# Four mixers and four expert stages on one core: weight copies moved into a mixer, GpSimd's splits reordered, last additions reordered

## The chip, the cores and the metric

The kernel runs on one NeuronCore of a Trainium2 chip. The metric is the device time of one execution in microseconds (us), the median of several executions. A profiled execution of the same program gives the trace that is read here.

## What is computed

The input x has shape 8 x 64 x 16 x 16. Four layers follow each other. Each layer first adds a mixer of the channel-normalised x, then turns x into 2048 tokens of 64 features and adds an expert stage of the layer-normalised tokens. All arithmetic is float32.

```
x = x + mixer_l(layernorm_channels(x))
t = tokens(x)
t = t + experts_l(layernorm(t)); x = image(t)
```

- Mixer 0 is a linear attention over depthwise and pointwise convolutions of q, k and v.
- Mixer 1, the graph mixer, computes the cosines of all pairs of 2048 tokens and normalises each token by a sum of exponentials.
- Mixer 2, the conditional mixer, is a bottleneck of a 1x1, a 3x3 and a 1x1 convolution. The weights of the first two are mixed from four sets for each image, by routing weights that come from pooled sums through a sigmoid.
- Mixer 3 binarises the image and applies a 3x3 convolution.
- The expert stages compute every expert for every token and weigh the result by the top two gates. Stages 0, 2 and 3 have 16 experts and the form `(silu(x w1) * (x w2)) w3`. Stage 1 has 8 experts and the form `gelu(x W1 + b1) W2 + b2`.

## The kernel before

x is kept in `X`, 128 partitions (two groups of four images times 64 channels) by 1024 columns, worked on in two chunks (`ch`) of 512 columns. Every engine has its own program, and semaphores tie them together; nothing reorders work at run time.

**Precision.** Products run in a 32-bit form with fewer mantissa bits, so each float32 operand is kept as a rounded part and a remainder. For expert weights ScalarE rounds (`round_up` L497 and `round_down` L513) and GpSimd subtracts (`split_up` L520 into `w_lo`, `split_down` L526 into `dn`). For hidden values ScalarE rounds (L738, `hid_hi`) and GpSimd subtracts (L770, `hid_lo`).

**An expert stage** walks over pairs: one expert, one chunk of tokens, two halves. The pairs of one step are pipelined over TensorE (first product L573 in stage 1, L560 and L563 in the others), ScalarE (activation L727 or L730), VectorE (L909 writes `hid`), ScalarE (L738), GpSimd (L770) and TensorE (second product, L604). `down(p)` on TensorE waits for the remainder of its half; L612 is the last expert's second product, which needs no remainder. From the fifth pair on, the weighing factors of a pair, 512 KB spread to all partitions, come by DMA from `shares` in DRAM through a ring of four buffers (`shares_sync`, L470). `shares_sync` of stage l also issues the loads of the weights of stage l + 1 between the ring's copies (`ffn_load_one`, L447 and L450): ten loads of 256 KB for a stage of 16 experts, half of that for stage 1. GpSimd's `split_down` frees the weight buffer and so lets the next load start (`w_split`).

**The end of a stage** is `residual` on VectorE: the two 64-row parts of the accumulated banks 6 and 7 are added to `X`, L919 twice and then L924 twice for each chunk. The next normalisation (`ln_center` L346 to `ln_vector` L400 and L406) starts from `X`.

**GpSimd's order** around the mixers is written in its program: in mixer 0 the splits of stage 0 as soon as ScalarE has rounded; before the conditional mixer one `split_up`, then, after the semaphore `pooled`, the other `split_up`, the `split_down` and the splits of the second half of the weights. `cond_gpsimd` runs ahead of stage 1: it waits for five small loads (`mats2_loaded`), makes eightfold copies of three small matrices (L1739 and L1740) and masks, and ends with `w3pad` (L1748) after stage 1's gates. `binary_gpsimd` clears `WB_hi` and `WB_lo` and, after stage 2's gates, computes `WB_lo` (L1908).

**The conditional mixer** is a chain through VectorE, TensorE and ScalarE: pooled sums (L1842), routing product, sigmoid, batch-norm constants (L1848 to L1854, four values each), mixing (L1860 to L1867, `wpad`), first convolution (L1786), ReLU, second routing with `pm2` (L1871) and `t2rep` (L1873), mixing of the 3x3 weights (L1880, L1882 three times, `w2bd` L1885), second convolution (L1798), third (L1804). `keep_warm` (L536) puts TensorE products of no use between them; `WARM_COND` says how many.

**SP's order** is `shares_sync(0)`, `graph_sync` (the copies into and out of the graph mixer's token layout), `cond_sync` (24 small loads), `shares_sync(1)`, and so on.

Of the kernel before, what the change touches and what calls it, by code (L numbers as in the profile page):

```python
# [27 lines left out]
P = 128  # L28
J = B // 2
# [45 lines left out]
WARM_COND, WARM_BIN = (10, 8, 12), 12  # L75
# [9 lines left out]
def build(nc, x, L0_conv_qkv_w, L0_conv_qkv_b, L0_conv_dw3_w, L0_conv_dw3_b, L0_conv_pw3_w, L0_conv_pw3_b,  # L85
# [14 lines left out]
    with ExitStack() as ctx:  # L100
# [133 lines left out]
        r1_n, ew1_n, ew2_n = take(C, C), take(C, C), take(W2C * 9, C)  # L234
        r2_n, w3_n = take(W2C, C), take(W2C, C)
        r2_rep, w3_rep = (take(P, C).rearrange("p (b n) -> p b n", b=B) for _ in range(2))
        ew2_rep = take(9 * P, C).rearrange("p (t b n) -> p t b n", t=9, b=B)
# [158 lines left out]
        def ln_vector(dve, k):  # L396
# [12 lines left out]
            if k and k % 2 == 0:  # L409
                scaled(0)  # L410
                inverse(1)
            else:
                inverse(1)
                scaled(0)
# [40 lines left out]
        def shares_sync(sp, l):  # L455
# [5 lines left out]
            per = 2 * len(up_w[l + 1]) + 1 if l < 3 else 1  # L461
            loads, done = PARTS[l + 1] * per if l < 3 else 0, 0
# [403 lines left out]
        def ffn_vector(dve, l):  # L866
# [46 lines left out]
            def residual(ch):  # L913

                cols = slice(ch * CH, (ch + 1) * CH)
                for half in range(2):
# [4 lines left out]
                for half in range(2):  # L921
# [3 lines left out]
                        .then_inc(S("x_updated"), 1)  # L925

# [555 lines left out]
        def graph_sync(sp):  # L1482
            z_load(sp, 0)
            z_store(sp, 0)
# [199 lines left out]
        def cond_sync(sp):  # L1684
# [6 lines left out]
            for dst, src in ((r2_n, L2_conv_r2_W), (w3_n, L2_conv_w3),  # L1691
                             (ew2_n, L2_conv_ew2.rearrange("e (o n) -> (e o) n", n=W2C * 9)),
# [15 lines left out]
        def cond_gpsimd(pool):  # L1708
# [28 lines left out]
            pool.wait_ge(S("mats2_loaded"), 16 * 5)  # L1737
            for dst, src in ((r2_rep, r2_n), (w3_rep, w3_n)):
                nc.gpsimd.tensor_copy(dst, src.unsqueeze(1).broadcast_to([C, B, W2C])).then_inc(S("rep_done"), 1)  # L1739
            nc.gpsimd.tensor_copy(ew2_rep, ew2_n.rearrange("p (i t) -> p t i", t=9).unsqueeze(2).broadcast_to([C, 9, B, W2C]))\  # L1740
                .then_inc(S("rep_done"), 1)
# [3 lines left out]
            band(mask3, [[-W2C, J], [-W2C * J, 2]], W2C)  # L1745
            pool.wait_ge(S("w2_placed"), 1)
            pool.wait_ge(S("disp_done"), 2)
# [3 lines left out]
        def cond_turn(pe):  # L1751
# [5 lines left out]
            pe.wait_ge(S("rep_done"), 3)  # L1757
            nc.tensor.transpose(ps[:, 6, C:2 * C], r2_rep.rearrange("p b n -> p (b n)"), I64)
            nc.tensor.transpose(ps[:, 6, 3 * C:4 * C], w3_rep.rearrange("p b n -> p (b n)"), I64)
            for t in range(9):  # L1760
                at = t * C if t < 8 else 4 * C
                mm = nc.tensor.transpose(ps[:, 7 if t < 8 else 6, at:at + C], ew2_rep[:, t].rearrange("p b n -> p (b n)"), I64)
# [391 lines left out]
```

## Time and profile before

| | us |
|---|---|
| median of 3 executions | 662.38 (662.19 to 662.86) |
| profiled execution, its own time | 667.88 |
| its span in the trace | 666.3 |
| TensorE busy | 597.4 (90%) |
| VectorE busy | 492.7 (74%) |
| ScalarE busy | 410.0 (62%) |
| GpSimd busy | 349.5 (52%) |

Times in the trace count from the start of the span. By the trace, mixer 0 lasts to about 133 us, stage 0 to 247, the graph mixer to 308, stage 1 to 377, the conditional mixer to 416, stage 2 to 531, mixer 3 to 548 and stage 3 to the end.

### The profile page before, as it was taken

The numbers are of one execution on the slowest core, as the hardware profiler recorded it, in microseconds if no ns is written. First come the engines' busy times: TensorE is split into PE (matmuls) and PEld (weight loads), VectorE is DVE, ScalarE is ACT, GpSimd is POOL, SyncE is SP. The second block draws the span as 40 slices with busy tenths as digits, with TensorE's granted clock in tenths as the row PEclk, the third lists the DMA queues.
The fourth block names the chain that finished last, engine by engine and source line by source line (L and its number), as shares of the span: only waits on it lengthen the run. The fifth ranks groups of instructions, "written<-read, shape, count | busy, mean of one in ns | idle before, by whom it ended". The sixth has DMA issues, their size and how long they took to land. (4 is left out here: it accounts for less than half of the span.)

```text
span 666.3 us, 10424 instructions
## 1 busy us (share of the span) xinstructions
PE 597.4 (90%) x3123; PEld 443.7 (67%) x3123; DVE 492.7 (74%) x853; ACT 410.0 (62%) x800; POOL 349.5 (52%) x326
## 2 busy tenths in 40 slices
PE   7899999889999992889987867999999998999995
PEld 5577777467786761577653555777868666778674
DVE  3899995378889862795754464788898737888986
ACT  2769652356776762674786621767767735677673
POOL 4200023307897970102597324079979750799794
PEclk9899999999999996799899777799999999999999
DMA  2400004005976602002299300058988000677561
GB/s 43 82 1 1 2 1 80 0 1 149 233 197 162 188 11 33 0 2 46 46 231 208 61 1 0 1 141 224 243 205 223 16 1 0 162 189 190 164 186 35
DMA packets 56235, 62.64 MB, mean 94 GB/s; under 512 B 15800, under 2 KB 31296, under 8 KB 56192
## 3 DMA queue, kind: packets, MB, share of 16 engines
q1 hardware_dynamic: 55312, 61.31, 38.5%
q10 hardware_dynamic: 880, 0.79, 0.6%
q8 instruction: 24, 0.39, 0.2%
q14 instruction: 19, 0.16, 0.1%
HBM read 59.98 MB, written 1.05 MB: 92 GB/s over the span
## 5 line engine op out<-in xcount | busy, mean ns | idle before, releaser
L770 POOL TENSOR_TENSOR hid_lo<-area,hid_hi 128x512 fp32r<-128x512 f32 x216 | 275.0, 1297 | 85.7 <-ACT hid_hi L738 80.1
L730 ACT ACTIVATE ps<-ps 128x512 f32<-128x512 f32 x168 | 98.4, 586 | 64.0 <-DVE area L909 36.1
L909 DVE TENSOR_TENSOR area<-ps,area 128x512 f32<-128x512 f32 x192 | 123.2, 682 | 19.6 <-DMA area<-shares 12.3
L738 ACT ACTIVATE hid_hi<-area 128x512 fp32r<-128x512 f32 x216 | 134.6, 623 | 0.5 <-PE ps L604 0.2
L897 DVE TENSOR_TENSOR area<-ps,area 128x512 f32<-128x512 f32 x168 | 108.2, 686 | 27.2 <-PE ps L563 23.4
L560 PE MATMUL ps<-x,w_hi 128*128 128x512 f32 x384 | 125.8, 404 | 2.5 <-ACT ps L730 2.1
L563 PE MATMUL ps<-x,w_lo 128*128 128x512 f32 x384 | 122.0, 399 | 0.0
L604 PE MATMUL ps<-hid_hi,dn 128*128 128x512 f32 x216 | 92.3, 427 | 5.5 <-POOL hid_lo L770 5.5
L560 PEld LDWEIGHTS ps<-x,w_hi 128*128 128x128 f32 x384 | 72.8, 190 | 26.3 <-ACT ps L730 5.4
L604 PE MATMUL ps<-hid_lo,dn 128*128 128x512 f32 x216 | 85.8, 397 | 0.0
L563 PEld LDWEIGHTS ps<-x,w_lo 128*128 128x128 f32 x384 | 73.0, 190 | 16.9
L520 POOL TENSOR_TENSOR w_lo<-raw_up,w_hi 128x1024 fp32r<-128x1024 f32 x9 | 25.7, 2868 | 110.3 <-ACT w_hi L497 90.0
L1404 DVE SCALAR_TENSOR_TENSOR area<-area 128x544 f32<-128x544 f32 x88 | 61.8, 781 | 1.1 <-ACT area L1043 1.1
L604 PEld LDWEIGHTS ps<-hid_hi,dn 128*128 128x128 f32 x216 | 40.9, 189 | 28.4 <-POOL hid_lo L770 13.7
L604 PEld LDWEIGHTS ps<-hid_lo,dn 128*128 128x128 f32 x216 | 40.9, 190 | 9.1 <-issue 1.9
L536 PE MATMUL ps<-warm 128*128 128x512 f32 x117 | 34.4, 447 | 0.0
L536 PEld LDWEIGHTS ps<-warm 128*128 128x128 f32 x117 | 25.0, 219 | 5.8 <-issue 0.3
L346 PE MATMUL ps<-X,center 128*128 128x512 f32 x32 | 19.9, 721 | 7.7 <-DVE X L924 1.7
L369 ACT ACTIVATE sq<-ps 128x512 f32<-128x512 f32 x16 | 9.6, 597 | 26.5 <-PE ps L346 26.4
L406 DVE TENSOR_TENSOR xn<-ps,xc 128x512 f32<-128x512 f32 x16 | 11.1, 692 | 17.6 <-PE ps L359 11.4
L888 DVE TENSOR_TENSOR area<-ps,area 128x512 f32<-128x512 f32 x32 | 20.7, 683 | 3.3 <-PE ps L588 2.0
L727 ACT ACTIVATE ps<-ps,b1T 128x512 f32<-128x512 f32 x24 | 15.8, 660 | 9.9 <-DVE area L909 9.4
(331 smaller groups left out, 946.2 us busy)
## 6 DMA issues: line engine op xcount, KB each, us to landing
area<-shares SPq DMA_DIRECT2D x96, 512.0 KB, 5.3
raw_up<-in_L_ffn_w SPq DMA_DIRECT2D x16, 256.0 KB, 6.5
area<-in_L_ffn_w SPq DMA_DIRECT2D x10, 256.0 KB, 7.9
raw_dn<-in_L_ffn_w SPq DMA_DIRECT2D x4, 256.0 KB, 5.9
shares<-area SPq DMA_DIRECT2D x4, 128.0 KB, 2.3
raw_up<-in_L_ffn_W SPq DMA_DIRECT2D x2, 256.0 KB, 7.1
out<-X SPq DMA_DIRECT2D x2, 256.0 KB, 3.3
X<-in_x SPq DMA_DIRECT2D x1, 256.0 KB, 3.9
```

What stands on the lines that cost most here:

```text
L520: nc.gpsimd.tensor_tensor(w_lo[:, es, k, :], raw_of(l, n)[0][:, :, k, :], w_hi[:, es, k, :].bitcast(F32), ALU.subtract)
L536: nc.tensor.matmul(ps[:, bank, :], warm[:, 0:P], warm[:], start=True, stop=True)
L560: nc.tensor.matmul(ps[:, 2 * k + half, :], w_hi[:, e, k, :], x2[:, cols[half]], start=True, stop=False)
L563: nc.tensor.matmul(ps[:, 2 * k + half, :], w_lo[:, e, k, :], x2[:, cols[half]], start=False, stop=True).then_inc(S("h2_done") if k else S( ...
L604: mm = nc.tensor.matmul(ps[:, 6 + half, :], dn[:, e], part[:, u % NB, :], start=(e == 0 and part is hid_hi and not gelu), stop=(e == E - 1 ...
L730: nc.scalar.activation(act_s[:, c % 2, :] if early else ps[:, 4 + c % 2, :], ps[:, c % 2, :], ACT.Silu)\
L738: nc.scalar.activation(hid_hi[:, c % NB, :], hid[:, c % NB, :], ACT.Copy).then_inc(S("hid_hi"), 1)
L770: nc.gpsimd.tensor_tensor(hid_lo[:, c % NB, :], hid[:, c % NB, :], hid_hi[:, c % NB, :].bitcast(F32), ALU.subtract).then_inc(S("hid_lo"), 1)
L888: nc.vector.tensor_tensor(hid[:, c % NB, :], ps[:, 4 + c % 2, :], gated[:, c % NB, :], ALU.mult)\
L897: nc.vector.tensor_tensor(gated[:, c % NB, :], ps[:, 2 + c % 2, :], ring[:, c // 2 % RING, c % 2, :], ALU.mult)\
L909: nc.vector.tensor_tensor(hid[:, c % NB, :], ps[:, 4 + c % 2, :], ring[:, c // 2 % RING, c % 2, :] if gelu else gated[:, c % NB, :], ALU.m ...
L1404: ins = nc.vector.scalar_tensor_tensor(o, src, par[:, t, w:w + 1], o, ALU.mult, ALU.add)
```

## The change

- `shares_sync` loads the next stage's weights in stages 0 and 2 alone. Stage 2's weights are loaded by `graph_sync`, on SP, after the graph mixer's token layout has been loaded and before its result is stored.
- The eightfold copies of the three small matrices are no longer made by GpSimd: the loads of `cond_sync` write each matrix eight times, and the transposes read the taps of `ew2_rep` with a step of nine.
- GpSimd's program gets new waits and a new order: in mixer 0 the splits wait for `vkm_done` of 4; `w3pad` moves from the start of stage 1 to behind the first `split_up` of stage 2; the next splits wait for `wpad_done` and for `w2bd_done`; the computation of `WB_lo` moves from the start of stage 2 to mixer 3.
- The pooled sums of the conditional mixer are made in two halves, the first inside the normalisation.
- `residual` of the second chunk adds in straight order: both additions of the first half, then both of the second.
- `WARM_COND` goes from (10, 8, 12) to (10, 6, 8).

```diff
-WARM_COND, WARM_BIN = (10, 8, 12), 12
+WARM_COND, WARM_BIN = (10, 6, 8), 12
@@ ln_vector
             if k and k % 2 == 0:
                 scaled(0)
+                if k == 4:
+                    dve.wait_ge(S("ln_done"), 2 * 4 + 1)
+                    nc.vector.tensor_reduce(sums1[:, 0:2], xn[:, 0:CH].rearrange("p (j s) -> p j s", s=SP), AX, ALU.add)\
+                        .then_inc(S("sums1"), 1)
                 inverse(1)
@@ shares_sync
-            per = 2 * len(up_w[l + 1]) + 1 if l < 3 else 1
-            loads, done = PARTS[l + 1] * per if l < 3 else 0, 0
+            ahead = l in (0, 2)
+            per = 2 * len(up_w[l + 1]) + 1 if ahead else 1
+            loads, done = PARTS[l + 1] * per if ahead else 0, 0
@@ residual
+                first(0)
+                if ch:
+                    second(0)
+                    first(1)
+                else:
+                    first(1)
+                    second(0)
+                second(1)
@@ graph_sync
             z_load(sp, 0)
+            sp.wait_ge(S("z_loaded"), 16 * B)
+            ffn_load(sp, 2)
             z_store(sp, 0)
@@ cond_sync
-            for dst, src in ((r2_n, L2_conv_r2_W), (w3_n, L2_conv_w3),
-                             (ew2_n, L2_conv_ew2.rearrange("e (o n) -> (e o) n", n=W2C * 9)),
+            for dst, src in ((r2_rep, L2_conv_r2_W.unsqueeze(1).broadcast_to([C, B, W2C])),
+                             (w3_rep, L2_conv_w3.unsqueeze(1).broadcast_to([C, B, W2C])),
+                             (ew2_rep, L2_conv_ew2.rearrange("e (o n) -> (e o) n", n=W2C * 9).unsqueeze(1)
+                              .broadcast_to([C, B, W2C * 9])),
@@ cond_gpsimd
-            pool.wait_ge(S("mats2_loaded"), 16 * 5)
-            for dst, src in ((r2_rep, r2_n), (w3_rep, w3_n)):
-                nc.gpsimd.tensor_copy(dst, src.unsqueeze(1).broadcast_to([C, B, W2C])).then_inc(S("rep_done"), 1)
-            nc.gpsimd.tensor_copy(ew2_rep, ew2_n.rearrange("p (i t) -> p t i", t=9).unsqueeze(2).broadcast_to([C, 9, B, W2C]))\
-                .then_inc(S("rep_done"), 1)
...
+        def cond_gpsimd_pad(pool):
             pool.wait_ge(S("w2_placed"), 1)
-            pool.wait_ge(S("disp_done"), 2)
@@ cond_turn
-            pe.wait_ge(S("rep_done"), 3)
...
+            taps = ew2_rep.rearrange("p b (n t) -> p t (b n)", t=9)
@@ cond_vector
-            nc.vector.tensor_reduce(sums1, xn[:].rearrange("p (j s) -> p j s", j=J), AX, ALU.add).then_inc(S("sums1"), 1)
-            dve.wait_ge(S("sums1"), 1)
+            nc.vector.tensor_reduce(sums1[:, 2:J], xn[:, CH:].rearrange("p (j s) -> p j s", s=SP), AX, ALU.add).then_inc(S("sums1"), 1)
+            dve.wait_ge(S("sums1"), 2)
@@ binary_gpsimd
+        def binary_gpsimd_low(pool):
             pool.wait_ge(S("wb_hi"), 1)
-            pool.wait_ge(S("disp_done"), 3)
@@ block.gpsimd
             bias_gpsimd(pool)
+            pool.wait_ge(S("vkm_done"), J)
             for n in range(2):
                 split_up(pool, 0, n, (0, 1))
...
             split_up(pool, 2, 0, (0,))
-            pool.wait_ge(S("pooled"), 2)
+            cond_gpsimd_pad(pool)
+            pool.wait_ge(S("wpad_done"), 1)
             split_up(pool, 2, 0, (1,))
             split_down(pool, 2, 0)
+            pool.wait_ge(S("w2bd_done"), 1)
             split_up(pool, 2, 1, (0, 1))
             split_down(pool, 2, 1)
             binary_gpsimd(pool)
...
             split_up(pool, 3, 0, (0,))
+            binary_gpsimd_low(pool)
             pool.wait_ge(S("xb_done"), 2)
```

## Rows read from the trace of the kernel before

**Rows 1.** Busy time by stretch: graph mixer, middle of stage 1 (clock, DMA share, GB/s last).

```profile
280.00:300.00 20.00, 17.32 (x93) 13.96 (x91) 19.12 (x48) 15.91 (x31) 0.00 (x0) 1.00 0.00 2
340.00:366.00 26.00, 19.99 (x68) 11.35 (x68) 13.19 (x20) 19.81 (x36) 21.89 (x18) 1.00 1.07 209
```

**Rows 2.** Stage 1, GpSimd's remainders (L770) alone: stretch, length, busy, clock, DMA.

```profile
326.50:371.00 44.50, 37.67 (x30) 0.95 0.97 202
```

**Rows 3.** Timeline of stage 1, VectorE and GpSimd: start, length, instruction, [idle before, releaser].

```profile
338.61 1.29 DVE L909 TENSOR_TENSOR area<-ps,area 128x512 f32<-128x512 f32 x2 [3.20 <-DMA area<-shares]
...
340.68 12.53 POOL L770 TENSOR_TENSOR hid_lo<-area,hid_hi 128x512 fp32r<-128x512 f32 x10 [1.50 <-ACT hid_hi L738]
```

**Rows 4.** Timeline of stage 1, SP's queue: the first load of stage 2's weights.

```profile
335.85 0.69 SPq L447 DMA_DIRECT2D raw_up<-in_L_ffn_w  x1
```

**Rows 5.** Busy time by stretch: three stretches at the lower clock.

```profile
366.70:373.10 6.40, 5.32 (x9) 2.67 (x9) 2.28 (x4) 5.88 (x8) 4.24 (x3) 0.50 0.89 149
387.00:393.60 6.60, 5.24 (x13) 4.22 (x14) 3.67 (x6) 0.00 (x0) 0.99 (x1) 0.50 0.01 2
404.50:410.60 6.10, 5.94 (x14) 4.77 (x15) 0.11 (x1) 0.00 (x0) 3.24 (x3) 0.50 0.00 0
```

**Rows 6.** Timeline of the conditional mixer, VectorE.

```profile
382.74 1.22 DVE L1842 TENSOR_REDUCE area<-xn 128x4 f32<-128x1024 f32 x1
...
384.60 2.19 DVE L1850 TENSOR_TENSOR area<-area 128x4 f32<-128x4 f32 x1
386.83 1.19 DVE L1852 TENSOR_TENSOR area<-area 128x4 f32<-128x4 f32 x1
...
397.94 3.21 DVE L1882 SCALAR_TENSOR_TENSOR area<-area 128x144 f32<-128x144 f32 x3
401.19 3.42 DVE L1885 TENSOR_TENSOR area<-area 128x1152 f32<-128x1152 f32 x1
```

**Rows 7.** Timeline of the conditional mixer, GpSimd.

```profile
384.44 2.34 POOL L520 TENSOR_TENSOR w_lo<-raw_up,w_hi 128x1024 fp32r<-128x1024 f32 x1 [10.71 <-DVE area L1846]
...
398.50 4.90 POOL L520 TENSOR_TENSOR w_lo<-area,w_hi 128x1024 fp32r<-128x1024 f32 x2 [10.50 <-ACT w_hi L497]
```

**Rows 8.** Timeline of the conditional mixer, TensorE.

```profile
388.92 3.78 PE L536 MATMUL ps<-warm 128*128 128x512 f32 x8
392.50 2.52 PE L1786 MATMUL ps<-xn,area 128*128 128x256 f32 x8
...
404.66 7.18 PE L1798 MATMUL ps<-area 128*128 128x256 f32 x18 [2.87 <-DVE area L1885]
```

**Rows 9.** Timeline, VectorE: like instructions elsewhere, with GpSimd idle.

```profile
290.58 1.35 DVE L1636 TENSOR_TENSOR area<-area 128x1152 f32<-128x1152 f32 x1
...
428.08 0.42 DVE L835 SCALAR_TENSOR_TENSOR gating<-gating,rank 128x256 f32<-128x256 f32 x1
```

**Rows 10.** Timeline, VectorE: the end of stage 2.

```profile
528.85 0.68 DVE L919 TENSOR_TENSOR X<-ps,X 64x512 f32<-64x512 f32 x1 [0.64 <-PE ps L612]
529.57 1.42 DVE L924 TENSOR_TENSOR X<-ps,X 64x512 f32<-64x512 f32 x2
```

**Rows 11.** Timeline of stages 1 and 2 at their starts: TensorE, VectorE, GpSimd.

```profile
319.09 2.76 PE L536 MATMUL ps<-warm 128*128 128x512 f32 x6
...
313.77 2.85 DVE L805 TENSOR_TENSOR x<-xn,x 64x512 fp32r<-64x512 f32 x2
...
422.69 1.41 DVE L805 TENSOR_TENSOR x<-xn,x 64x512 fp32r<-64x512 f32 x2
...
431.56 3.25 POOL L1908 TENSOR_TENSOR WB_lo<-area,WB_hi 64x576 fp32r<-64x576 f32 x2 [23.83 <-DVE disp L859]
```

**Rows 12.** The page's DMA issues: KB each, median us to landing.

```profile
raw_up<-in_L_ffn_w SPq DMA_DIRECT2D x16, 256.0 KB, 6.5
```

**Rows 13.** Timeline of mixer 0: VectorE's fourth `vkm`, GpSimd's first splits.

```profile
53.64 0.24 DVE L1363 TENSOR_SCALAR sq<-headmask,ps 128x16 f32<-128x16 f32 x1
...
95.56 9.23 POOL L520 TENSOR_TENSOR w_lo<-raw_up,w_hi 128x1024 fp32r<-128x1024 f32 x2 [70.67 <-ACT w_hi L497]
```

More of the change, by code:

```diff
@@ L233, in build @@
         used[0] = 2 * CH + 2 * NB * CH
-        r1_n, ew1_n, ew2_n = take(C, C), take(C, C), take(W2C * 9, C)
-        r2_n, w3_n = take(W2C, C), take(W2C, C)
+        r1_n, ew1_n = take(C, C), take(C, C)
         r2_rep, w3_rep = (take(P, C).rearrange("p (b n) -> p b n", b=B) for _ in range(2))
-        ew2_rep = take(9 * P, C).rearrange("p (t b n) -> p t b n", t=9, b=B)
+        ew2_rep = take(9 * P, C).rearrange("p (b n) -> p b n", b=B)
         r1T, r2T, ew1T, w3T = (take(C) for _ in range(4))
@@ L915, in residual, with first @@
                 cols = slice(ch * CH, (ch + 1) * CH)
-                for half in range(2):
+                def first(half):
                     rows = slice(64 * half, 64 * half + 64)
@@ L920, in residual, with second @@
                         .then_inc(S("x_half"), 1)
-                for half in range(2):
+                def second(half):
                     rows = slice(64 * half, 64 * half + 64)
@@ L1756, in cond_turn @@
             turn(6, 2 * C, ew1_n)
-            pe.wait_ge(S("rep_done"), 3)
             nc.tensor.transpose(ps[:, 6, C:2 * C], r2_rep.rearrange("p b n -> p (b n)"), I64)
             nc.tensor.transpose(ps[:, 6, 3 * C:4 * C], w3_rep.rearrange("p b n -> p (b n)"), I64)
+            taps = ew2_rep.rearrange("p b (n t) -> p t (b n)", t=9)
             for t in range(9):
                 at = t * C if t < 8 else 4 * C
-                mm = nc.tensor.transpose(ps[:, 7 if t < 8 else 6, at:at + C], ew2_rep[:, t].rearrange("p b n -> p (b n)"), I64)
+                mm = nc.tensor.transpose(ps[:, 7 if t < 8 else 6, at:at + C], taps[:, t, :], I64)
             mm.then_inc(S("w2_turned"), 1)
```

## The prediction

> **What bounds the kernel now.** I read the page's busy shares first: TensorE works in 90% of the span, so most of the stages with 16 experts are its own, and a change that leaves their products alone can win only where TensorE waits or runs at its lower clock. The table by stretch comes next. In the graph mixer the DMA engines stand idle at full clock, while in the middle of stage 1 they are full (share 1.07, 209 GB/s) and TensorE has work in 20.0 of 26.0 us only [rows 1]. The view of one line's instructions shows who is slow there: GpSimd makes 30 remainders in 37.67 us, 1.26 us each, within 44.5 us, so it stood idle for 6.83 us of a stage that it could have filled [rows 2]. It works without a pause for ten in a row (12.53 us), after an idle 1.50 us that goes back to VectorE's wait of 3.20 us for a ring copy [rows 3]. In stage 1 two products and a remainder for each half make GpSimd the pace, and the ring's copies interrupt it. Last I read the timelines of the conditional mixer. It is a chain of short steps, and two of VectorE's sequences in it take far longer than their sizes explain: 2.19 and 1.19 us for four columns, and 6.63 us for L1882 and L1885 [rows 6]. Each stands exactly beside GpSimd's splits [rows 7].
>
> **The weight loads.** Ten loads of 256 KB leave stage 1. In the graph mixer they need some 13 us at 209 GB/s (2.6 MB), and behind them on SP's queue stands only the store of the mixer's result, at the end of its 60 us: cost nothing. They wait for the split that frees the buffer, which stands early in GpSimd's program there. If that cover were gone, they would delay the store by what is left of the 13 us. In stage 1 the ring's 512 KB for each pair need 2.5 us at the measured 209 GB/s, GpSimd's own pace; without the loads GpSimd should run through. The idle before 340.68 I leave, since the first load was issued at 335.85 [rows 4], and the copy that VectorE awaited was by then on its way. That leaves 6.83 - 1.50 = 5.33 us; the middle additions of `residual` keep a little. I take **5.2 us**, between 4.0 (if those additions still stop GpSimd for over a microsecond) and 6.8 (if the first idle goes too).
>
> **The clock at the end of stage 1.** From 366.7 to 373.1 TensorE ran at 0.50 of its clock, 1.2 GHz, with 5.32 us of work in it [rows 5], after a stretch in which it had mostly waited for remainders. At full clock half of that, 2.6 us, would go. The last pairs still have gaps at GpSimd's pace, so I take **1.1**, between 0 and 2.6.
>
> **The straight order of the last additions.** Both L924 follow the last L919 now, 1.42 us for two [rows 10]; the first of them fits in the idle 0.64 us ahead of the last L919, which it delays by under 0.1. That is 0.6 us at the end of each of four stages, where the next normalisation or the final store waits: **2.4 us**, between 1.4 and 2.6.
>
> **Pooled sums.** 1.22 us for 1024 columns become 0.61 behind the normalisation [rows 6]; the first half stands ahead of a reciprocal and delays that by up to 0.3. I take **0.35**, 0 to 0.6.
>
> **Batch-norm constants.** With GpSimd's split behind `wpad_done`, L1850 and L1852 take at most 0.42 us each, what 256 columns take [rows 9], in place of 2.19 + 1.19: 2.5 to 3.4 us. I take **2.9**. All of it is on the chain, as the routing product waits for VectorE.
>
> **Fewer warm products.** L1786 starts as the eight end, 392.7; two cost 0.95 us [rows 8]. VectorE's weights come 2.9 us earlier, so six are over before them: **0.9**, 0 to 0.95. The shorter third set (eight for twelve) ends within the chain of the 3x3 weights, so it gives nothing of its own.
>
> **The 3x3 weights.** L1882 three times and L1885 cost 6.63 us [rows 6]. Free of GpSimd they cost at most 3 x 0.42 + 1.35 = 2.61 [rows 9], and 144 columns less than 256: I take **4.2**, 4.0 to 4.4. Against it, the splits that now start at `wpad_done` run beside `pm2` and `t2rep`, as a split lasts 2.34 [rows 7]: both steps come 2 to 4 us after it, by when one and a half are done. I take a loss of **0.4**, 0 to 3.6. The second half's splits, two of L520 (4.90) and one of L526, now lie beside the second convolution, 7.18 us, in which VectorE has nothing to do; what waits for the memsets behind them, `binary_place`, stands beside stage 2's gates, at 428 us [rows 9], 20 us later.
>
> **The clock in the mixer.** L1786 took 2.52 us and L1798 7.18, both mostly at 0.50 [rows 5, 8]; before each TensorE had waited, 2.87 us before L1798 [rows 8]. Full clock would give 1.26 and 3.6. The first wait nearly vanishes with the constants; I take **0.9** and **1.6**, from 0 to those ends.
>
> **Moved with it.** `WB_lo` leaves the start of stage 2, where it takes 3.25 us beside VectorE's L805; at the start of stage 1, beside GpSimd's copies, L805 took 2.85 us for two against 1.41 at the start of stage 2 [rows 11]. TensorE's products follow soon after, so of 1.4 I take **0.3**, 0 to 1.4. At the start of stage 1 the same 1.4 us give nothing: TensorE's products and warm products there last to 321.85 [rows 11], whatever VectorE does. The replicas by DMA are new: three loads of 512 runs, issued right behind the graph mixer (308 us). The nearest row is `raw_up`, 512 runs of 512 bytes, 6.5 us to landing [rows 12]; so by about 316.5, at most 1.5 us after TensorE wants them. I take a loss of **0.3**, 0 to 1.5. `w3pad` now stands beside the normalisation and `WB_lo` in mixer 3 beside another: 0.3 each, **0.6**, 0 to 3.0 (one 1.4, one 1.6).
>
> The Trainium skill, in "DMA: Bandwidth & Descriptors", section "Specifications", says that runs under 512 bytes make the DMA engines read, modify and write; two of these loads have runs of 64 bytes. No run here shows its price, and the sum goes by the row above.
>
> **Mixer 0.** The new wait there does nothing: `vkm_done` counts four for each of three rounds, so 4 is reached with the row at 53.64, and GpSimd's splits start only at 95.56, released by ScalarE [rows 13]. Cost and gain nothing.
>
> **The sum.** 5.2 + 1.1 + 2.4 + 0.35 + 2.9 + 0.9 + 4.2 + 0.9 + 1.6 + 0.3 = 19.85, less 0.4 + 0.3 + 0.6 = 1.3, gives 18.55 us. The profiled execution's 667.88 becomes 649.3. It stands 5.50 above the median of 662.38, and I carry that over: **643.8**. With every bound at its bad end the gain would be about 4, at its good end 27.
>
> **Rivals.**
> - *The ring alone fills the DMA engines in stage 1.* For it: VectorE waited 3.20 us at 338.61, when hardly a weight load was on its way [rows 3, 4]. Against it: ten remainders without a pause while ring and loads together moved some 209 GB/s [rows 1, 3]. Then 1.5 of the 5.2 us come: 647.5. Chance 0.13.
> - *The clock does not come back anywhere*: TensorE still waits in the same places, with fewer warm products to bridge them. 3.6 us less: 647.4. Chance 0.17. *It comes back everywhere*: 3.9 more, 639.9. Chance 0.12.
> - *The lock only moves.* L1850 ended as GpSimd's split did (386.79 against 386.78 [rows 6, 7]): VectorE waits for a whole instruction of GpSimd. If `pm2`, `t2rep` and the normalisation's small steps each meet a split or `w3pad`, the losses rise from 1.0 to about 5.7: 648.5. Chance 0.09. This is the rule in the Trainium skill, "SBUF — State Buffer", section "SBUF: two separate sides": whichever of the two starts first holds the shared ports for its whole instruction, and VectorE's copies and scalar steps in their fast modes need them too. By that rule single-operand steps are no safer than L1850.
> - *Slower:* the replicas land so late that stage 1 starts late; TensorE stands in order before its turns, and everything behind. It decides once they land 20 us after what I took, at about 336; at 341 the time is 667. `raw_up`'s 6.5 us speaks against it. Chance 0.02.
> - *Mixer 0's wait does act*, and takes the splits (9.23 us) from VectorE's path: a further microsecond, 643; it is inside the forecast.
>
> **How the numbers follow.** The forecast's own case, 641 to 646, has 0.45; the rivals above 0.13, 0.17, 0.12, 0.09 and 0.02; 0.02 are left for no change at all. 643.8 is the likeliest case. A range from 638 to 651 takes in the forecast and all rivals but the slower one and the tails of the others, and leaves out some 0.15. About 0.2% (1.3 us) is what a measurement of this kernel can tell from no change. Faster by more: 0.95; within: 0.02; slower: 0.03.
>
> **What would show it.** In the changed kernel's profile L909 should wait for the ring once, at the start of stage 1, and L770's 30 there should span 39 to 41 us. L1850 and L1852 should take about 0.2 us each, L1882 and L1885 together under 2.7. The clock of L1798 tells the clock step: 3.6 to 4.5 us is back, 7 is not. `pm2` or `t2rep` of over a microsecond shows the lock moved. The last L919 should stand behind an L924 at each end of a stage. The forecast is wrong if ring waits stay through stage 1, or if TensorE waits for the turns before stage 1.

## The result, and the profile after

The changed kernel took 645.96 us (median of four executions, 641.46 to 648.74) against 662.36 us for the kernel before (662.19 to 662.86): 16.4 us faster. The ratio given by the comparison is 0.9714, with a 95% interval of 0.9674 to 0.9755; it is not the quotient of the two medians, which is 0.9752 and lies inside the interval. The forecast was 643.8 us, a gain of 18.55.

Both traces are single executions: the changed kernel's is its fastest (641.46), that of the kernel before (667.88) is slower than its median. So I cut each span at the ends of the last writes of the residual `X` (in the timeline of VectorE, start plus length) and compare stage by stage. The first column holds the start of the program and mixer 0. The table has the two traces, a second trace of the changed kernel, and one of the kernel before with another start; the last two come from the experiments below.

| stretch, us | start + mixer 0 | stage 0 | graph | stage 1 | conditional mixer | stage 2 | mixer 3 | stage 3 |
|---|---|---|---|---|---|---|---|---|
| before | 134.03 | 113.23 | 60.85 | 68.91 | 39.75 | 114.22 | 17.87 | 113.49 |
| after | 129.18 | 112.50 | 61.22 | 59.87 | 28.63 | 113.55 | 17.88 | 113.00 |
| after, again | 132.61 | 112.51 | 61.46 | 62.94 | 28.97 | 113.70 | 17.88 | 113.12 |
| before, other start | 127.42 | 112.56 | 61.46 | 69.13 | 38.50 | 114.67 | 17.88 | 112.38 |

Behind mixer 0 the first two rows sum to 528.32 and 506.65 us, a gain of 21.7; with the third row the gain is 17.7. Two stages hold nearly all of it: stage 1 (6 to 9 us) and the conditional mixer (about 11). The start differs by 4.85 us between the first two rows, but that is not the change: the one edit there, the wait in mixer 0, leaves the stretch from the first mask of the second round to the end of the mixer as it was (33.84 us before, 33.86 after).

**Stage 1.** GpSimd's timeline (start, length, engine, line, tiles, count, in brackets the idle time before and what ended it), to be read against [rows 2, 3]:

```profile
321.12 25.11 POOL L774 TENSOR_TENSOR hid_lo<-area,hid_hi 128x512 fp32r<-128x512 f32 x20 [15.44 <-ACT hid_hi L742]
346.89 12.50 POOL L774 TENSOR_TENSOR hid_lo<-area,hid_hi 128x512 fp32r<-128x512 f32 x10 [0.67 <-PE ps L608]
```

The 30 remainders take 38.27 us where they took 44.47 (326.50 to 370.97): twenty in a row, 0.67 us idle, ten in a row. That is 6.2 of the 9.0 us; 2.7 more lie behind the last remainder (3.38 us to the end of the stage for 6.05). The waits of VectorE there (engine, line, releaser: total us, times, longest):

```profile
DVE area L913 <- DMA area<-shares: 2.8, 2, 1.7
```

Two waits for a ring copy are left, both early (1.71 us before 331.64 and 1.11 before 334.04); in the kernel before the same view has six of L909, 12.3 us in all. At the end of the stage the clock is full in this trace (stretch, length, busy time of TensorE, weight loads, VectorE, ScalarE and GpSimd, granted clock, DMA share, GB/s):

```profile
353.00:358.00 5.00, 3.62 (x13) 1.83 (x11) 2.77 (x4) 5.00 (x8) 5.00 (x5) 1.00 0.00 0
358.00:363.00 5.00, 4.96 (x22) 3.13 (x21) 2.95 (x6) 3.12 (x5) 4.73 (x4) 1.00 0.00 0
```

**The conditional mixer.** VectorE's timeline, which answers to [rows 6]:

```profile
368.61 0.69 DVE L1859 TENSOR_REDUCE area<-xn 128x2 f32<-128x512 f32 x1
...
369.94 0.16 DVE L1867 TENSOR_TENSOR area<-area 128x4 f32<-128x4 f32 x1
370.13 0.16 DVE L1869 TENSOR_TENSOR area<-area 128x4 f32<-128x4 f32 x1
...
376.76 0.90 DVE L1888 TENSOR_SCALAR area<-area 128x8 f32<-128x8 f32 x1 [2.78 <-ACT area L1836]
378.32 0.22 DVE L1890 COPY area<-area 64x128 f32<-64x128 f32 x1 [0.67 <-ACT area L1840]
...
379.61 1.18 DVE L1899 SCALAR_TENSOR_TENSOR area<-area 128x144 f32<-128x144 f32 x3
380.82 1.36 DVE L1902 TENSOR_TENSOR area<-area 128x1152 f32<-128x1152 f32 x1
```

GpSimd's, which answers to [rows 7]:

```profile
374.06 2.35 POOL L524 TENSOR_TENSOR w_lo<-raw_up,w_hi 128x1024 fp32r<-128x1024 f32 x1 [11.34 <-DVE area L1884]
376.37 1.26 POOL L530 TENSOR_TENSOR dn<-raw_dn,dn 128x512 fp32r<-128x512 f32 x1
382.26 4.75 POOL L524 TENSOR_TENSOR w_lo<-area,w_hi 128x1024 fp32r<-128x1024 f32 x2 [4.63 <-DVE area L1902]
```

and TensorE's, which answers to [rows 8]:

```profile
371.38 1.66 PE L540 MATMUL ps<-warm 128*128 128x512 f32 x6
374.04 1.99 PE L1803 MATMUL ps<-xn,area 128*128 128x256 f32 x8 [1.00 <-DVE area L1884]
...
378.91 3.68 PE L540 MATMUL ps<-warm 128*128 128x512 f32 x8
382.43 4.05 PE L1815 MATMUL ps<-area 128*128 128x256 f32 x18
```

The two batch-norm steps went from 2.19 and 1.19 us to 0.16 each, the 3x3 weights from 6.63 to 2.54. The route mask `pm2` (L1888) now takes 0.90 us and ends at 377.66, as GpSimd's L530 does at 377.63. The first convolution waits 1.00 us for VectorE behind its six warm products; the second starts when its eight warm products end (382.59), 0.4 us after its weights (382.18), and runs at full clock, 4.05 us for 7.18. In the kernel before the weights of the first convolution were ready at 391.50, by this row of VectorE's timeline, and the convolution started at 392.50 [rows 8]; here they are ready at 373.98 and it starts at 374.04.

```profile
390.81 0.69 DVE L1867 TENSOR_TENSOR area<-area 128x512 f32<-128x512 f32 x1
```

**The ends of the stages**, here of stage 2, against [rows 10]:

```profile
502.10 0.68 DVE L925 TENSOR_TENSOR X<-ps,X 64x512 f32<-64x512 f32 x1 [1.36 <-PE ps L616]
502.82 0.69 DVE L932 TENSOR_TENSOR X<-ps,X 64x512 f32<-64x512 f32 x1
503.54 0.69 DVE L925 TENSOR_TENSOR X<-ps,X 64x512 f32<-64x512 f32 x1
504.26 0.69 DVE L932 TENSOR_TENSOR X<-ps,X 64x512 f32<-64x512 f32 x1
```

From the first to the end of the last it is 2.85 us. Before it was 3.46 (527.53 to 530.99).

### The profile page after: what moved, and what is told of

It reads as the page before. It is cut to its first block and busy times, and to the rows that moved or that the text cites. A ratio compares the mean times of both kernels' runs of the same rounds, so it can differ in the third digit from the quotient of the medians.

```text
span 639.7 us, 10411 instructions
## 1 busy us (share of the span) xinstructions
PE 582.8 (91%) x3117; PEld 436.4 (68%) x3117; DVE 484.2 (76%) x854; ACT 408.7 (64%) x800; POOL 342.3 (54%) x323
## 5 line engine op out<-in xcount | busy, mean ns | idle before, releaser
L608 PE MATMUL ps<-hid_hi,dn 128*128 128x512 f32 x216 | 90.3, 418 | 4.4 <-POOL hid_lo L774 4.4
L524 POOL TENSOR_TENSOR w_lo<-raw_up,w_hi 128x1024 fp32r<-128x1024 f32 x9 | 25.8, 2872 | 105.3 <-ACT w_hi L501 87.3
L540 PE MATMUL ps<-warm 128*128 128x512 f32 x111 | 32.9, 449 | 0.0
L1586 ACT ACTIVATE area<-ps 128x2048 f32<-128x2048 f32 (+15 forms) x16 | 17.3, 1082 | 7.3 <-PE ps L1547 3.7
L345 PE MATMUL ps<-X,center 128*128 128x512 f32 x32 | 18.4, 679 | 3.9 <-DMA X<-in_x 1.8
```

The costliest lines, as they stand in the source:

```text
L524: nc.gpsimd.tensor_tensor(w_lo[:, es, k, :], raw_of(l, n)[0][:, :, k, :], w_hi[:, es, k, :].bitcast(F32), ALU.subtract)
L540: nc.tensor.matmul(ps[:, bank, :], warm[:, 0:P], warm[:], start=True, stop=True)
L608: mm = nc.tensor.matmul(ps[:, 6 + half, :], dn[:, e], part[:, u % NB, :], start=(e == 0 and part is hid_hi and not gelu), stop=(e == E - 1 ...
```

## The experiments

My theory was that of the forecast: stage 1 gains because the weight loads no longer compete with the ring, the conditional mixer because VectorE no longer meets GpSimd's splits, and each stage end 0.6 us by the order. Its rivals were that the ring alone fills the DMA engines, and that the clock, not the lock, decides the mixer. The first four ran on one chip, where the kernel before had a median of 663.84 us.

**The changed kernel again**, no edit.

> The changed kernel once more, nothing in it altered, to find out where its executions differ. Its four times so far lie from 641.46 to 648.74 us (median 645.96), the longer ones at a lower mean clock (0.957 against 0.964). Theory A: the difference lies in stretches that the change does not touch, above all the start of the program, where the kernel before ran TensorE at half its clock around 28 to 32 us and lost some 4 to 5 us against the changed kernel's trace; then a longer execution shows the first product of mixer 0 (behind the weight vectors) some 3 to 5 us later, and the conditional mixer as long as in the first trace, 28.6 us from the last addition of stage 1 to its own. Rival B: the fewer warm products leave the conditional mixer's clock to chance; then that mixer takes 31 to 36 us in a longer execution and the start is the same.

Measured: 646.71 us (641.58 to 649.40); ratio to before 0.973 (0.9683 to 0.9777). The kernel before itself ran from 660.68 to 668.30 on this chip, so the spread does not come with the change. The profiled execution (648.82) is the third row of the table: 3.4 us more in the start, 3.1 in stage 1, 0.3 in the conditional mixer. Theory A holds for the start, but it leaves out stage 1; rival B did not occur in this trace, though later ones show a part of it (below). The start, TensorE's timeline, the changed kernel's first trace and then this one:

```profile
6.32 3.78 PE L345 MATMUL ps<-X,center 128*128 128x512 f32 x4 [1.80 <-DMA X<-in_x]
9.89 2.03 PE L351 MATMUL ps<-meansel,sq 128*128 128x2 f32 x16
```

```profile
9.70 3.41 PE L351 MATMUL ps<-meansel,sq 128*128 128x2 f32 x16
```

The same 16 products take 2.03 us or 3.41, and those behind them up to 18.1 us likewise. That this is the clock is read from these lengths: the trace's record of the clock begins, at full clock, only at 10.3 us in the first trace and at 17.8 in the second. In stage 1, 1.5 us of the 3.1 lie ahead of the first remainder, where the granted clock is 0.50 from 321.60 to 325.00, and 1.7 behind the last one. The end of stage 1 in this second trace (stretch, as above):

```profile
361.50:366.50 5.00, 4.50 (x10) 2.36 (x10) 0.79 (x2) 4.48 (x5) 5.00 (x4) 0.66 0.00 0
```

Here the mean clock is 0.66, in the first trace it was 1.00. The same code fell to half clock for a part in one execution and not in the other. The Trainium skill, in "TensorE: Matmul & The Clock Gate", section "What's actually happening", says that the activity check runs freely and is not reset when a kernel starts, so the moment of a clock change differs between executions. These two traces agree, with 10.3 us in one and 17.8 in the other.

**The weight loads back in stage 1.**

```
-            ahead = l in (0, 2)
-            per = 2 * len(up_w[l + 1]) + 1 if ahead else 1
+            per = 2 * len(up_w[l + 1]) + 1 if l < 3 else 1
...
-            sp.wait_ge(S("z_loaded"), 16 * B)
-            ffn_load(sp, 2)
```

> Only the place of stage 2's weight loads is undone: they are issued in stage 1 again and no longer in the graph mixer. Theory: the ten loads and the ring together fill the DMA engines in stage 1; without them GpSimd runs through. Then stage 1, from the end of the graph mixer to its own last addition, goes from 59.9 us back to 66 to 67, GpSimd's 30 remainders span about 44.5 us instead of 38.3, and the time rises by 5 to 7.5 us. The graph mixer stays within 0.5 us of its length with the loads (61.2 us from the end of stage 0). Rival: the ring alone fills the DMA engines; then stage 1 grows by no more than 1.5 us and VectorE waits for ring copies in both kernels.

Measured: 652.96 us, 6.25 more than the changed kernel in the same comparison. Stage 1 takes 68.32 us, the remainders 44.62 (323.80 to 368.42). GpSimd's pauses are back in the second half of the stage:

```profile
351.54 2.54 POOL L773 TENSOR_TENSOR hid_lo<-area,hid_hi 128x512 fp32r<-128x512 f32 x2 [1.55 <-ACT hid_hi L741]
...
365.92 2.50 POOL L773 TENSOR_TENSOR hid_lo<-area,hid_hi 128x512 fp32r<-128x512 f32 x2 [2.30 <-ACT hid_hi L741]
```

and the view of waits shows what is behind ScalarE:

```profile
DVE area L912 <- DMA area<-shares: 13.8, 8, 3.5
```

13.8 us in eight waits for the ring, against 2.8 in two. The rival falls. The graph mixer takes 61.25 us here without the loads, against 61.22 and 61.46 with them, and in the first trace the last of them is issued at 263.62, 34 us before the store of the mixer's result (297.59): no cost is seen there.

**GpSimd's splits by the old conditions.**

```
-            pool.wait_ge(S("wpad_done"), 1)
+            pool.wait_ge(S("pooled"), 2)
...
-            pool.wait_ge(S("w2bd_done"), 1)
```

> GpSimd's splits in the conditional mixer start by the old conditions again (behind the pooled sums, and no wait for the 3x3 weights); all else as in the changed kernel. Theory: each of GpSimd's splits holds up VectorE's instructions that work on the same memory. Then the two batch-norm instructions take 2.2 and 1.2 us in place of 0.16 each, the four instructions of the 3x3 weights about 6.6 in place of 2.5, the second convolution's start comes 7 us later and it runs at half its clock again (7.2 us in place of 4.05), while the route mask (0.90 us beside a split) goes back to about 0.2. The mixer grows from 28.6 us to 36 to 39, the time by 7 to 10 us. Rival: the clock alone, kept up by other things, made the difference; then the mixer grows by less than 4 us and the instructions of VectorE stay short.

Measured: 655.53 us, 8.8 more; the conditional mixer takes 37.71. VectorE and GpSimd in its trace:

```profile
377.20 2.20 DVE L1867 TENSOR_TENSOR area<-area 128x4 f32<-128x4 f32 x1
379.43 1.18 DVE L1869 TENSOR_TENSOR area<-area 128x4 f32<-128x4 f32 x1
...
388.14 0.23 DVE L1888 TENSOR_SCALAR area<-area 128x8 f32<-128x8 f32 x1 [4.04 <-ACT area L1836]
...
390.33 3.22 DVE L1899 SCALAR_TENSOR_TENSOR area<-area 128x144 f32<-128x144 f32 x3
393.59 3.38 DVE L1902 TENSOR_TENSOR area<-area 128x1152 f32<-128x1152 f32 x1
```

```profile
377.03 2.34 POOL L524 TENSOR_TENSOR w_lo<-raw_up,w_hi 128x1024 fp32r<-128x1024 f32 x1 [8.70 <-DVE area L1863]
...
390.90 4.86 POOL L524 TENSOR_TENSOR w_lo<-area,w_hi 128x1024 fp32r<-128x1024 f32 x2 [10.30 <-ACT w_hi L501]
```

All the long durations of before are back, L1867 ends with L524 (379.40 and 379.37), and `pm2` is short again. Undoing these two waits is enough to bring them back. The second convolution took 5.81 us behind a wait of 4.04, partly at half clock, not 7.2.

**The old order of the last additions.**

```
                 first(0)
-                if ch:
-                    second(0)
-                    first(1)
-                else:
-                    first(1)
-                    second(0)
+                first(1)
+                second(0)
                 second(1)
```

> Only the order of the last additions of each stage is undone: both additions of the first kind ahead of both of the second. Theory: the end of every stage comes 0.6 us later, so the time rises by 2.4 us (1.4 to 2.6). Rival: the next normalisation's first half, or the start of the store, hides a part of it; then the next stage's first product or the end of the program comes no more than 0.3 us later at each of the four places, 1.2 us in all.

Measured: 650.29 us, 3.6 more. The end of stage 2:

```profile
508.07 0.68 DVE L925 TENSOR_TENSOR X<-ps,X 64x512 f32<-64x512 f32 x1 [1.36 <-PE ps L616]
509.39 0.68 DVE L925 TENSOR_TENSOR X<-ps,X 64x512 f32<-64x512 f32 x1 [0.64 <-PE ps L616]
510.10 1.42 DVE L932 TENSOR_TENSOR X<-ps,X 64x512 f32<-64x512 f32 x2
511.55 0.20 DVE L399 RECIPROCAL rstd<-sd 128x8 f32<-128x8 f32 x1
```

It is 3.45 us again for 2.85, and VectorE's next step of the normalisation starts 0.03 us behind it, 0.04 in the changed kernel: nothing hides the 0.6. Four times that is 2.4. The other 1.2 us of the median lie within the spread, and the two ratios' intervals overlap (0.9747 to 0.9839, and 0.9683 to 0.9777), so the 2.4 rest on the rows. Stage 2 is 2.4 us longer in this trace (115.92); its first 17 us ran at a mean clock of 0.70 against 0.80 in the changed kernel's first trace, so most of that is not the order.

**The wait in mixer 0 made to act.** The next four ran together (before: 664.03 us).

```
-            pool.wait_ge(S("vkm_done"), J)
+            pool.wait_ge(S("vkm_done"), 2 * J)
```

> The new wait in mixer 0 is raised from four to eight, so that GpSimd's splits begin only when VectorE's second round of key and value masks is done. Theory: at four the wait is over long before the splits and does nothing; the splits that run beside the second round stretch three of its four steps from 0.23 to 2.13, 2.18 and 1.10 us. At eight these go back to about 0.23 each, VectorE's round ends some 4 us earlier, and TensorE, which waits only about 1.0 to 1.5 us there in all, gains that: from the first mask of the second round to the end of mixer 0 it is 33.85 us now, 32.4 to 33.0 then, and the time falls by 0.8 to 1.5 us. Rival: GpSimd, started later, holds up something else (the normalisation behind the mixer, the first products of stage 0); then the masks are short but the mixer or stage 0 (112.5 us) grows by as much, and the time stays within 0.5 us or rises.

Measured: 647.36 us, ratio 0.9751 (0.9701 to 0.9800). The masks are short, all four like this first one; in the changed kernel the first two took 2.13 and 2.18 us, as the splits (90.65, two in 9.28 us) lay beside them:

```profile
100.31 0.23 DVE L1380 TENSOR_SCALAR sq<-headmask,ps 128x16 f32<-128x16 f32 x1
```

From the first mask (L1379, 100.11) to the end of mixer 0 (132.78) it is 32.67 us instead of 33.85, as expected: as changed the wait does nothing, raised to eight it is worth 1.2 us in that stretch. All traces bear this out: 32.53 to 32.67 us in the three with eight, 33.82 to 33.86 in the eleven without. The median does not show it.

**The old warm products.**

```
-WARM_COND, WARM_BIN = (10, 6, 8), 12
+WARM_COND, WARM_BIN = (10, 8, 12), 12
```

> Only the number of warm products in the conditional mixer is as in the kernel before: 10, 8, 12 in place of 10, 6, 8. Theory: the second set costs nothing, as TensorE now waits 1.00 us for VectorE behind six of them and two more are 0.43 to 0.5; the third set of twelve ends 0.9 to 1.8 us after the 3x3 weights, so the second convolution starts that much later and the mixer grows from 28.6 to 29.4 to 30.4. The clock of the second convolution does not change (4.05 to 4.6 us). Rival: the warm products that are now missing cost clock; then the mixer stays at 28.6 or becomes shorter, because the convolutions run faster than 1.99 and 4.05 us.

Measured: 648.57 us; the mixer takes 31.05, more than I expected.

```profile
377.07 2.11 PE L540 MATMUL ps<-warm 128*128 128x512 f32 x8
379.73 1.99 PE L1803 MATMUL ps<-xn,area 128*128 128x256 f32 x8 [0.55 <-DVE area L1884]
...
384.81 5.49 PE L540 MATMUL ps<-warm 128*128 128x512 f32 x12
390.09 4.48 PE L1815 MATMUL ps<-area 128*128 128x256 f32 x18
```

At full clock the second set costs nothing, since 0.55 us of waiting is left behind eight. The third is another matter: twelve take 5.49 us, all at half clock (0.50), and hold up the convolution until 390.09, though its weights end at 388.08 (386.72 + 1.36). But that is the clock as much as the number. In the trace of the experiment before, whose conditional mixer is that of the change, the third set runs at full clock:

```profile
384.96 2.09 PE L540 MATMUL ps<-warm 128*128 128x512 f32 x8
388.29 4.16 PE L1815 MATMUL ps<-area 128*128 128x256 f32 x18 [1.24 <-DVE area L1902]
```

Eight end at 387.05, 1.2 us ahead of the weights. Sets of six, eight and ten took 1.66, 2.09 and 2.57 us at full clock, so four more are about 0.9 us, and twelve would be over in time too (an estimate from these rows). The mixer is 2.1 to 2.4 us longer than in the changed kernel's two traces, but only 1.0 longer than in the trace of seven warm-up products below (30.05), where eight ran at half clock in the same place (3.78 us). What the shorter third set gives thus lies between nothing and some 2 us, by where half clock falls.

**The smaller split later.**

```
-            split_down(pool, 2, 0)
             pool.wait_ge(S("w2bd_done"), 1)
+            split_down(pool, 2, 0)
```

> The smaller split of the first half (1.26 us) is placed behind the wait for the 3x3 weights, so that GpSimd does not work when VectorE makes the route mask. Theory: in the changed kernel that split holds the mask up, 0.90 us in place of 0.23, and this lies on the mixer's path. Then the mask takes about 0.23, the route product waits 1.0 us in place of 1.68, and the mixer falls from 28.6 to 27.9 us; GpSimd's later split is hidden beside the second convolution. Rival: the third set of warm products ends last, not the 3x3 weights; then the mask is short, but the second convolution starts no earlier relative to that set, and the mixer stays within 0.2 us.

Measured: 648.45 us (ratio 0.9778, 0.9733 to 0.9823); the mixer takes 28.16 instead of 28.63.

```profile
381.39 0.23 DVE L1888 TENSOR_SCALAR area<-area 128x8 f32<-128x8 f32 x1 [2.78 <-ACT area L1836]
```

```profile
382.87 3.40 PE L540 MATMUL ps<-warm 128*128 128x512 f32 x8
386.20 4.41 PE L1815 MATMUL ps<-area 128*128 128x256 f32 x18
```

The mask falls from 0.90 to 0.23, so the split did hold it. From the start of the mask to that of the second convolution it is 4.81 us for 5.67. The mask gives 0.67 of that; the rest comes as the warm products, 3.40 us for 3.68, hold the convolution less far behind its weights (384.79 + 1.36 = 386.15). The convolution then takes 4.41 us for 4.05, which leaves the mixer 0.47. Again the median does not show it.

**More warm-up at the start.**

```
-WARM0, WARM_GRAPH, WARM_LN = 4, 24, 3
+WARM0, WARM_GRAPH, WARM_LN = 7, 24, 3
```

> Seven warm-up products at the start of the program in place of four, to fill the 1.6 to 1.8 us in which TensorE waits for the first input. Nothing of the change lies there: the question is where the executions differ. In the five traces of the changed kernel and its variants the first two products of the first normalisation run at full or at half clock by chance, and the first mask of mixer 0 or the end of mixer 0 differs by up to 3.7 us with it. Theory: with the wait filled the clock rises before the variance products (2.0 us in place of 3.4 for 16) in nearly every execution; the end of mixer 0 comes at 128 to 130 us, and the spread of the times shrinks from 7 to some 4 us, as the other part of it lies in stage 1 (60 to 63 us) and stays. Rival: the clock at the start does not depend on this wait; then the end of mixer 0 lies between 129 and 134 as before and the median stays at 646 to 647.

Measured: 644.15 us (642.46 to 645.33; ratio 0.9711, 0.9667 to 0.9755), the lowest median of all, but its interval overlaps the changed kernel's. The small spread (2.87 us) tells nothing of the start, as the old warm products had 2.88. The conditional mixer took 30.05 us in this trace (second convolution 5.21): rival B of the first experiment in kind, though below the 31 to 36 us that it named.

**The small gains together**: seven warm-up products, the wait of eight, the smaller split later, and

```
-WARM_COND, WARM_BIN = (10, 6, 8), 12
+WARM_COND, WARM_BIN = (10, 6, 5), 12
```

> The changed kernel with the three small gains found so far together: seven warm-up products at the start, the wait in mixer 0 raised to eight, the smaller split of the first half behind the 3x3 weights, and five warm products in the third set of the conditional mixer in place of eight (with the mask short, eight ended after the weights). Theory: the end of mixer 0 comes at about 128 us, the conditional mixer falls from 28.6 to 27.0 to 27.8, and the time to 641 to 643 us against 644.15 with the warm start alone. Rival: five products do not bridge the wait for the 3x3 weights; then the second convolution runs at half its clock for a part (5 to 7 us in place of 4.1 to 4.6), the mixer takes 29 or more, and the time stays at 644.

Measured: 645.10 us (ratio 0.9721, 0.9674 to 0.9768; before 664.47). The rival came true in the trace, and the 16 products of the start took 3.41 us again in spite of the seven:

```profile
9.88 3.41 PE L351 MATMUL ps<-meansel,sq 128*128 128x2 f32 x16
...
384.91 1.42 PE L540 MATMUL ps<-warm 128*128 128x512 f32 x5
388.24 6.57 PE L1815 MATMUL ps<-area 128*128 128x256 f32 x18 [1.91 <-DVE area L1902]
```

The mixer took 30.28 us. So my theory of the start, that a filled wait fixes the clock there, fails as stated.

**The kernel before with the same start**, the same edit of `WARM0`.

> The kernel before, with seven warm-up products at the start in place of four, so that the change can be measured without the chance at the start of the program. Theory: the start's chance is as large in the kernel before (658 to 670 us in the last eleven executions) and has nothing to do with the change; the median falls by 2 to 4 us, to 660 to 662, the spread to some 4 us, and the difference to the changed kernel with the same start (644.15) is 16 to 18.5 us. Rival: the start helps only the changed kernel; then the median stays at 664 and the change is worth 20.

Measured: 662.09 us (658.47 to 666.75, twelve executions) against 664.47 for the kernel before; ratio 0.9996 (0.9959 to 1.0033). That is no difference that can be told, as the interval takes in 1. The spread of 8 us did not shrink to the 4 that I expected. It gives the last row of the table: in the kernel before, too, stage 1 (69.13) is as long as the first trace has it, and the conditional mixer (38.50) nearly so.

**The kernel before, that start, and the loads moved**, as in the change.

```
+            ahead = l in (0, 2)
...
+            sp.wait_ge(S("z_loaded"), 16 * B)
+            ffn_load(sp, 2)
```

> The kernel before with the same warm start, and of the change only the place of stage 2's weight loads: in the graph mixer in place of stage 1. Theory: the gain in stage 1 does not need the other edits; against the kernel before with the warm start alone the time falls by 5 to 7.5 us, and stage 1 goes from 67 to 69 us to 61 to 63.5. Rival: it is there only together with the others (as the end of the stage still runs at half its clock in the old order); then it is 3 us or less.

Measured: 656.44 us, 5.65 less than the kernel before with that start in the same comparison; the intervals of the two ratios do not touch (0.9837 to 0.9928, and 0.9959 to 1.0033). Stage 1 takes 62.14 us for 69.13, and GpSimd runs as in the changed kernel:

```profile
323.78 25.31 POOL L771 TENSOR_TENSOR hid_lo<-area,hid_hi 128x512 fp32r<-128x512 f32 x20 [4.56 <-ACT hid_hi L739]
349.78 12.50 POOL L771 TENSOR_TENSOR hid_lo<-area,hid_hi 128x512 fp32r<-128x512 f32 x10 [0.69 <-PE ps L605]
```

The gain does not need the other edits.

**The two edits with shorter stretches**: the wait of eight and the smaller split later, nothing else.

> The changed kernel with the two edits whose traces showed a shorter stretch, and the warm products as the change has them (10, 6, 8; four at the start): the wait in mixer 0 raised to eight, and the smaller split of the first half behind the 3x3 weights. Theory: their gains in the traces, 1.2 us in mixer 0 and 0.4 in the conditional mixer, add up and reach the end; from the first mask of the second round to the end of mixer 0 it is 32.7 us, the conditional mixer takes 28.0 to 28.3, and the median falls by 1.6 us, to some 645. Rival: a shorter stretch gives TensorE's clock another chance to fall behind it; then the two stretches are as short as expected, but the median stays at 646 to 649, as it did with each edit alone (647.36 and 648.45).

Measured: 646.66 us (ratio 0.9732, 0.9694 to 0.9770). Mixer 0 is as short as expected (98.71 to 131.24, 32.53 us), but the conditional mixer takes 30.25:

```profile
384.87 2.65 PE L540 MATMUL ps<-warm 128*128 128x512 f32 x8
388.19 6.55 PE L1815 MATMUL ps<-area 128*128 128x256 f32 x18 [0.68 <-DVE area L1902]
```

```profile
386.60:393.00 6.40, 5.72 (x14) 4.07 (x13) 1.50 (x2) 0.12 (x1) 4.78 (x3) 0.50 0.00 0
```

In the changed kernel's first trace a stretch at half clock fell on the warm products (3.68 us for eight), and the convolution ran at full clock. Here the warm products ran mostly at full clock (2.65) and the convolution at half. The rival holds. No version here is shown to beat the changed kernel.

## Why the prediction was right, point by point

- **Weight loads (5.2 us):** right in mechanism, a little low. The remainders' span fell by 6.2 in the pair of traces. With the loads in stage 1 it is 42.91 to 44.62 us in three traces, without them 38.20 to 39.29 in eleven. The first idle, which I left in, went too: I had assumed that VectorE's wait of 3.20 us came before the first load mattered. So the remainders span 38.3 us and not the 39 to 41 that I named. Ring waits remained twice, not once.
- **Graph mixer:** no cost seen, as said.
- **Clock at the end of stage 1 (1.1):** full in the first trace, 0.66 in the second; stage 1 gained 9.0 and 6.0 us. Behind the last remainder the gain is 2.7 and 1.0 us, of which 0.6 is the order; the 1.1 lies between the 2.1 and 0.4 that are left. Half clock at the start of the stage, 1.5 us in the second trace, was no term of mine.
- **Order (2.4):** 0.6 at a stage end, not hidden; undoing it cost 3.6 in the median, with intervals that overlap.
- **Pooled sums (0.35):** the reduction fell from 1.22 to 0.69; the small delay of the second half is still there. Not tried by itself.
- **Batch-norm constants (2.9) and 3x3 weights (4.2):** 3.06 and 4.09 by the rows. Putting the splits back brought the old durations back.
- **Fewer warm products (0.9): this step failed.** I gave the gain to the second set and nothing to the third. The 0.9 us came: the first convolution starts 0.06 us behind its weights for 1.00. But that was not by the number, and so it is luck. I had taken the 3.78 us of the eight as fixed, and that is half clock; at full clock eight take 2.11, and with the old warm products the convolution waited 0.55 us for its weights behind them. The third set, to which I gave nothing, holds the convolution when half clock falls on it: 2.0 us with twelve, 0.4 with eight in the first trace, none with eight at full clock.
- **Clock in the mixer (0.9 and 1.6):** I misread the rows of the first convolution. They show 0.50 only up to 393.6; over its 2.52 us the mean is 0.75. At full clock it takes 1.99, not 1.26, so 0.5 was to be had, and it came. At the second it is 3.1 in the first trace and 2.6 in the second. In the seven traces with GpSimd's waits in this mixer as changed it took 4.05 to 5.21 us, in the three with the smaller split later 4.41 to 6.57; in the kernel before 7.18 and, with the other start, 5.63. So the term can be 3.1 or 0.4, by where half clock falls.
- **The lock's other side (0.4):** it holds `pm2`, 0.67 us, and not `t2rep`. "SBUF — State Buffer" in the Trainium skill, section "SBUF: two separate sides", has a GpSimd instruction keep the shared ports to its end; `pm2` ended 0.03 us after L530, which agrees. With that split later `pm2` took 0.23. The rival in which every small step meets a split did not come.
- **Replicas (0.3), `w3pad` and `WB_lo` (0.6):** no loss seen. The turns started at 310.97 right behind the product before them, the 288 KB load landed in 3.5 us, the two with runs of 64 bytes (32 KB each) in 2.3 and 2.5, and mixer 3 takes 17.88 us for 17.87. None of these was undone by itself.
- **`WB_lo` away from stage 2 (0.3 gained):** the step beside it (L805, L809 in the changed kernel) fell from 2.29 to 1.40 us, but stage 2 fell by 0.5 to 0.7, of which 0.6 is the order; whether the 0.3 reached the end is not shown.
- **Mixer 0:** the wait does nothing, as said; raised to eight it gives the 1.2 us that the last rival named.
- **The sum (18.55):** 16.4 and 17.1 us in two comparisons of medians, 21.7 and 17.7 between traces behind mixer 0. Undone one at a time, the loads, GpSimd's waits and the order cost 6.25, 8.8 and 3.6 us in the median, together some 18.7 beside the 17.1 of the whole. That the sum came so near is partly luck: in the first pair of traces the loads gave 1.0 us more than I took, the end of stage 1 1.0 and the second convolution 1.5, and I had read the clock terms from one execution, 5.50 us longer than the median, in which that convolution took 7.18 us and not 5.63. In the second pair the clock took most of that back. The 1.3 us that I named as the least a measurement can tell is too small; the intervals of the ratios here reach 0.4% to either side, 2.7 us.

## What to carry to other kernels

Small VectorE steps that take microseconds beside GpSimd work are a reason to move GpSimd's work, if that has somewhere else to hide; and a ring that others depend on should not share its stage with loads that could run earlier. Recount warm products when a chain beside them becomes shorter, and count them at both clocks: a set that is over in time at full clock may hold up the work behind it at half. A gain of about a microsecond in a stretch is less than what TensorE's clock changes from execution to execution, so read it in the trace of that stretch and do not expect it in a median.

## What the runs showed of the hardware that I had not expected

TensorE's clock in short stretches behind waits is not settled by the code: the same 16 products took 2.03 or 3.41 us at the start, and the same second convolution 4.05 us, or 4.58 in a second execution. The executions of one kernel spread over 8 us on some chips (the kernel before: 660.68 to 668.30 us), though in the first comparison the kernel before stayed within 0.7 us. That the clock makes this spread is shown for the pairs of traces compared here only. What decides it from execution to execution was not found; filling the first wait with warm products did not settle it.
